# Early-fusion transformer block on one core: the first routing decision taken behind 12 images instead of 13, with three sure expert blocks instead of four

## The chip, the core and the metric

The kernel runs on one core of one Trainium2 chip. The metric is the device time of one execution in microseconds (us). The engines are named as the profile names them: PE is TensorE's matmul and PEld its weight load, DVE is VectorE, ACT is ScalarE, POOL is GpSimd, SP is SyncE, which here only issues DMAs. L12 is line 12 of the kernel whose profile is read; the changed kernel has its own line numbers.

## The reference

There are 16 images of 3 x 96 x 96 numbers and 16 texts of 77 x 256 numbers. Each image becomes 36 patches of 768 numbers, normed, projected to 256 and normed again; with a class token in front, the positions added and the text behind there are 114 tokens an image, 1,824 in all. Then

```python
h = tokens(x) ++ txt                                   # 16 x 114 x 256
h = h + attention(layernorm(h))                        # causal, 16 heads of 16
n = layernorm(h)
logits = n @ gate_w                                    # 8 experts
e = argmax(softmax(logits)); p = softmax(logits)[e]
h = h + p * (gelu(n @ w1[e] + b1[e]) @ w2[e] + b2[e])  # 256 -> 1024 -> 256
```

Every token goes through one expert alone, so the tokens have to be sorted by expert before the last line can be done densely.

## The kernel before, in words

All five engines have their own hand-written instruction stream, in order, tied together by semaphores. There is no scheduler: the order of the work is the order in which the code is written.

**Patches** (to about 46 us). Patches are transposed, projected and put in their places; the expert weights `w2` of all experts (8 MB) are loaded behind them.

**Attention steps** (46 to 197 us). `attention_steps` runs `attention(s, par)` on every engine for s = 0 to 16; steps 4 to 11 are a hardware loop of two steps a turn, the others are written out. Step s works on several images at once: scores, exponentials, transposed probabilities and the product with the values for image s (called f in the code), queries, keys and values for image s + 1 (n), softmax sums, output projection, residual and LN2 statistics for image s - 1 (b), transposition and router logits for image s - 2 (r). In one step PE goes through: scores (L1015), `normed_T` (L964), `project_qk` (L919), output projection (L1034), `find_logits` (L971), `probs_T` of head group 0 (L992), `project_v` (L925), `probs_T` of groups 1 to 3 (L992), transposition of a coming image (L911), masks (L931), softmax sums (L1072) and values (L1079). ACT goes through: copy of the normed rows (L717), exponentials of group 0 (L746), `copy_q` (L687), exponentials of groups 1 to 3 (L752), copies of the transposed probabilities of groups 0, 1 and 3 (L737), masks (L680), `copy_k` twice (L693), values (L702). DVE goes through: reciprocal of the sums (L1521), the largest scores (L1504), scaling of the output (L1530), subtraction of the largest (L1511), residual and LN2 statistics (L1567, L1575, L1586), copy of the transposed probabilities of group 2 (L1591), LN2 normalisation (L1493). POOL computes the reciprocal deviations in two operations (L518, L520). `copy_k(n, v)` writes the keys of the even heads (v = 0) or the odd heads (v = 1), the others as zeros, so that one matmul makes the scores of two heads.

**Two routings.** The experts' work is cut in blocks of 128 slots (`SLOT`), each block for one expert; there are 22 (`NBLK`). A block needs to know which tokens stand in it. Behind the first 13 images (`FIRST`) a first routing places whole blocks that are sure whatever comes later: 4 of them (`EARLY`, which follows from FIRST). Step FIRST + 1 (`choosing`, 14) picks the experts on DVE. Step FIRST + 2 (`routing`, 15) ranks the tokens on PE (`early_ranks`), turns ranks into slots on DVE between the ordinary operations, compares the slots with the numbers 0 to 127 (`find_slots`, L1441, one operation on 13 x 128 numbers) and writes `tagged1` (L1449). In the same step, after the masks and ten filler matmuls (`keep_awake`), PE waits for `tokens_tagged` and multiplies (`tell`, L957), so that each slot holds the number of its token; DVE reads it (`read_tokens`, L1454 to L1460) at the start of step 16, and POOL gathers the rows of blocks 0 and 1 (`load_block`, L575) in step 16, of blocks 2 and 3 after it. The second routing, over all 16 images, begins with the logits of image 15 and ends with `tell` at 216 us; the other 18 blocks (`LATE`) hang on it.

**Blocks** (202 us to the end). PE: `block_T` transposes the gathered rows (L1093, DVE copies them, L1626), `hidden` is the first product (L1108), `down` (L1121) or `down_whole` (L1135) the second. ACT applies gelu (L801) and splits `w2` (L791), DVE splits the activations (L1640, L1642) and `w2` (L1648) and finishes the block (L1658, L1663). SP loads the block's `w1` (1 MB) into a ring of four (`load_w1`, L451); POOL gathers four blocks ahead and scatters finished blocks (L583). After the second `tell` PE goes on with `hidden(2)`, `block_T(3)`, `down_whole(1)`, `hidden(3)`, and from there turns of `hidden`, `block_T`, `down`.

## Time and profile before

| | us |
|---|---|
| median of 3 runs | 367.11 (366.77 to 368.03) |
| the profiled execution, its own time | 366.17 |
| its span in the profile | 364.4 |
| PE busy | 337.2, 93% |
| DVE busy | 282.3, 77% |
| ACT busy | 217.5, 60% |
| POOL busy | 109.3, 30% |

The page cuts the span in 40 slices of 9.1 us. PE is busy to nine tenths or more in nearly all from the third on, with 8, 7, 8 tenths in slices 21 to 23 (182 to 210 us), where attention ends and the first blocks begin. TensorE's granted clock is full throughout. A matmul's recorded time holds its way through the array, so that two in a row overlap; the distance from start to start is what one costs.

### The profile page before, as it was taken

The page shows a single profiled execution, that of the slowest core. Times are in us where ns is not written, and L with a number is a line of the kernel's source. Part 1 is how long each engine was busy: PE and PEld are TensorE (multiplying, and loading weights), DVE is VectorE, ACT ScalarE, POOL GpSimd, SP SyncE. Part 2 cuts the span into 40 slices and gives each one's busy share as a digit, 9 for nine tenths or more (in the row PEclk, how much of TensorE's full clock was granted, in tenths as well). Part 3 has the DMA queues.
Part 4 walks back from the last instruction along what each step waited for, and adds up shares of the span by engine and source line. Part 5 has one row for each costly group of instructions (what it writes and reads, how often), then busy time and mean ns, then how long its engine had stood idle before and what let it go on. Part 6 is the DMA issues. An engine that isn't in the chain of part 4 may idle for free.

```text
span 364.4 us, 9752 instructions
## 1 busy us (share of the span) xinstructions
PE 337.2 (93%) x3329; PEld 296.5 (81%) x3329; DVE 282.3 (77%) x568; ACT 217.5 (60%) x548; POOL 109.3 (30%) x192
## 2 busy tenths in 40 slices
PE   4799999999999999999987899799999999999991
PEld 2477778887778878788865789799999999999991
DVE  1886878888888888888898466777878878878861
ACT  1463377777777777777772247546657657556540
POOL 5462522222222222230003302405225234233231
PEclk9999999999999999999999999999999999999998
DMA  7572079910000000000008698647467466562000
GB/s 189 155 218 91 23 258 351 334 63 28 28 20 22 18 24 19 25 26 27 27 28 267 196 382 283 202 154 268 166 213 253 163 241 218 169 257 87 30 3 0
DMA packets 24350, 50.35 MB, mean 138 GB/s; under 512 B 2130, under 2 KB 14587, under 8 KB 24195
## 3 DMA queue, kind: packets, MB, share of 16 engines
q1 hardware_dynamic: 20699, 41.56, 34.4%
q0 software_dynamic: 2816, 7.64, 6.2%
q10 hardware_dynamic: 808, 0.79, 0.7%
q8 instruction: 16, 0.26, 0.3%
q14 instruction: 11, 0.09, 0.1%
HBM read 43.78 MB, written 6.62 MB: 138 GB/s over the span
## 4 chain that ended last, share of the span: by engine, by line
PE 75%; DVE 7%; ACT 6%; DMA 5%; issue 4%; DVEq 0%; SPq 0%; POOL 0%; ACTq 0%; POOLq 0%
PE bank L1108 18%; PE bank L1121 14%; PE bank L919 8%; PE bank L992 7%; PE bank L1015 5%; PE bank L856 4%; PE bank L925 4%; PE bank L1034 3%; DMA rows_room<-token_rows,from_row 3%; DMA experts<-in_x_dram 2%; PE bank L1072 2%; PE bank L1135 2%; PE bank L1079 2%; ACT work L693 2%; ACT w_ring L737 2%
## 5 line engine op out<-in xcount | busy, mean ns | idle before, releaser
L1108 PE MATMUL bank<-blkT,w_ring 128*128 128x128 f32 x704 | 82.7, 275 | 0.0
L1108 PEld LDWEIGHTS bank<-blkT,w_ring 128*128 128x128 f32 x704 | 80.7, 192 | 0.1
L791 ACT ACTIVATE w_up<-experts 128x1024 fp32r x38 | 38.1, 1053 | 38.2 <-PE bank L1121 38.2
L801 ACT ACTIVATE rows_room<-bank,b1T 128x128 f32<-128x128 f32 x176 | 49.8, 366 | 15.1 <-PE bank L1108 14.5
L575 POOL DMA_INDIRECT rows_room<-token_rows,from_row x22 | 23.2, 1054 | 95.0 <-DVE blk_out L1663 89.9
L1121 PE MATMUL bank<-w_up,act_up 128*128 128x256 f32 x152 | 44.5, 293 | 1.9 <-DVE w_low L1648 1.9
L1648 DVE TENSOR_TENSOR w_low<-experts,w_up 128x1024 fp32r<-128x1024 f32 x38 | 44.7, 1218 | 0.1
L1121 PE MATMUL bank<-w_up,act_low 128*128 128x256 f32 x152 | 43.0, 283 | 0.0
L1121 PE MATMUL bank<-w_low,act_up 128*128 128x256 f32 x152 | 42.6, 280 | 0.0
L1504 DVE TENSOR_REDUCE smax<-bank 114x4 f32<-114x456 f32 x64 | 38.5, 624 | 4.5 <-PE bank L1015 4.5
L518 POOL TENSOR_TENSOR rs<-mv,eps 114x1 f32<-114x1 f32 (+1 forms) x31 | 6.0, 194 | 111.7 <-DVE mv L1586 92.3
L992 PE MATMUL bank<-ident,w_ring 114*114 114x114 f32 x256 | 33.5, 269 | 1.2 <-ACT w_ring L752 1.0
L737 ACT ACTIVATE w_ring<-bank 114x456 f32<-114x456 f32 x49 | 26.6, 548 | 11.8 <-PE bank L992 11.7
L583 POOL DMA_INDIRECT out_dram<-blk_out,to_row x22 | 27.2, 1235 | 18.3 <-DVE blk_out L1663 12.8
L1521 DVE RECIPROCAL work<-bank 128x228 f32<-128x228 f32 x16 | 25.3, 1582 | 9.4 <-PE bank L1072 9.4
L992 PEld LDWEIGHTS bank<-ident,w_ring 114*114 114x114 f32 x256 | 26.9, 138 | 6.4 <-ACT w_ring L752 2.0
L919 PE MATMUL bank<-work,attn_w 128*128 128x114 f32 x256 | 31.4, 276 | 0.0
L919 PEld LDWEIGHTS bank<-work,attn_w 128*128 128x128 f32 x256 | 29.9, 192 | 0.7 <-ACT work L676 0.4
L1121 PEld LDWEIGHTS bank<-w_up,act_up 128*128 128x128 f32 x152 | 28.6, 188 | 2.1 <-issue 2.1
L1640 DVE CAST act_up<-rows_room 128x1024 fp32r<-128x1024 f32 x19 | 13.3, 699 | 20.5 <-PE bank L1121 19.4
L1121 PEld LDWEIGHTS bank<-w_low,act_up 128*128 128x128 f32 x152 | 28.9, 190 | 0.0
L1511 DVE TENSOR_TENSOR w_ring<-bank,smax 114x456 f32<-114x456 f32 x48 | 28.6, 621 | 0.0
(181 smaller groups left out, 632.7 us busy)
## 6 DMA issues: line engine op xcount, KB each, us to landing
w_ring<-in_L_ffn_w_dram SPq DMA_DIRECT2D x22, 1024.0 KB, 5.1
experts<-in_L_ffn_w_dram SPq DMA_DIRECT2D x8, 1024.0 KB, 12.5
token_rows<-work SPq DMA_DIRECT2D x16, 228.0 KB
experts<-in_x_dram SPq DMA_DIRECT2D x3, 576.0 KB, 7.3
rows_room<-in_txt_dram SPq DMA_DIRECT2D x1, 1232.0 KB
attn_w<-in_L_ffn_b_dram SPq DMA_DIRECT2D x1, 1024.0 KB, 10.0
experts<-in_L_tok_W_proj_dram ACTq DMA_DIRECT2D x2, 384.0 KB, 5.5
experts<-in_L_attn_w_attn_dram SPq DMA_DIRECT2D x1, 768.0 KB, 4.9
```

The costliest lines, as they stand in the source:

```text
L583: pool.indirect_dma_start(out=out_rows, out_offset=bass.IndirectOffsetOnAxis(ap=to_row[:, k:k + 1].bitcast(U32), axis=0), in_=blk_out[:, k ...
L737: act.activation(probsT[:, g, :, :, :], bank[2 + g][0:T, 0:HG * T].rearrange("p (c v t) -> p c v t", c=EC, v=2), ACT.Copy).then_inc(copied, 1)
L791: act.activation(w2_up[:, part, :], w2_sb[:, bass.ds(e, 1), part, :], ACT.Copy)\
L801: ins = act.activation(actT[:, par, c, :], bank[2 * par + c // 4][:, c % 4 * 128:(c % 4 + 1) * 128], ACT.Gelu, bias=b1T[:, bass.ds(e * FC ...
L919: ins = pe.matmul(A[:, m * T:(m + 1) * T], w_attnT[:, k, m * 128:(m + 1) * 128], xnT[:, par, k, :], start=(k == 0), stop=(k == EC - 1))
L992: ins = pe.matmul(bank[2 + g][0:T, i * T:(i + 1) * T], probs[:, g, i, :], ident[0:T, 0:T], start=(i == 0), stop=(i == HG - 1), is_transpos ...
L1108: ins = pe.matmul(bank[2 * par + n][:, j * 128:(j + 1) * 128], w1_now[:, slot, c, f * 128:(f + 1) * 128], blkT[:, par, c, :], start=(c == ...
L1121: ins = pe.matmul(bank[4 + par][:, 0:E], a[:, c, :], w[:, c, :], start=(c == 0 and n == 0), stop=(c == FC - 1 and n == 2))
L1504: dve.tensor_reduce(smax[:, g, :], bank[2 + g][0:T, 0:HG * T].rearrange("p (h t) -> p h t", h=HG), AX.X, ALU.max, negate=(g == 0)).then_in ...
L1511: dve.tensor_tensor(probs[:, g, :, :], bank[2 + g][0:T, 0:HG * T].rearrange("p (h t) -> p h t", h=HG), smax[:, g, :].unsqueeze(2).to_broad ...
L1521: dve.reciprocal(rsum, OX[:, EC * T:2 * EC * T]).then_inc(rsum_done, 1)
L1648: dve.tensor_tensor(w2_low[:, part, :], w2_sb[:, bass.ds(e, 1), part, :], w2_up[:, part, :].bitcast(F32), ALU.subtract).then_inc(w2_split, 1)
```

## The change

FIRST goes from 13 to 12, and with it EARLY from 4 to 3 and LATE from 18 to 19. The choosing step is 13, the routing step 14, and the telling step 15. `early_ranks` writes to bank V instead of A, which the queries and keys of image 15 still use in step 14. `tell` of the first routing stands in step 15 after `find_logits`, `read_tokens` in step 15 between the third and fourth subtraction, the gathers of blocks 0 and 1 in step 15 of POOL, ahead of that step's reciprocal deviation. The ten filler matmuls are gone. The slots of the first routing are compared with 0 to 127 image by image: 12 operations on 128 numbers with a scalar from a new tile `own_slot`. The odd keys are written by DVE (`copy_odd_k`) in every step that has a next image, after the LN2 statistics and ahead of its copy of group 2. ACT does the exponentials of group 2 ahead of its first copy. Block 3 is now a late block: its weights, its gather and its transposition come later.

```diff
-    FIRST = 13
+    FIRST = 12
...
+    LN1_BEHIND = 3
...
-    assert EARLY == RING and LATE >= (B * T - EARLY * SLOT + X * (SLOT - 1)) // SLOT
+    assert EARLY == RING - 1 and LATE >= (B * T - EARLY * SLOT + X * (SLOT - 1)) // SLOT
...
+        own_slot = sb("own_slot", [T, FIRST])
...
             sp.dma_start(b2_bc, b2.partition_broadcast(128)).then_inc(ld_b2, 16)
-            load_w1(3)
             sp.wait_ge(blk_ex_done, 2)
             for k in range(EARLY, NBLK):
                 load_w1(k)
...
-                if isinstance(s, int) and s == B:
+                if isinstance(s, int) and s == FIRST + 3:
...
             load_block(2)
-            load_block(3)
             for par in range(2):
                 pool.wait_ge(st_x2[par], 8 * B)
             pool.wait_ge(from_row_done, 2)
+            load_block(RING - 1)
             load_block(RING)
...
                     exponentiate(1)
+                    exponentiate(2)
                     copy_pT(0)
-                    exponentiate(2)
                     exponentiate(3)
...
+                    act.wait_ge(odd_k_copied, n)
                     copy_k(n, 0)
-                    copy_k(n, 1)
...
             expert(2, 0)
+            act.wait_ge(blk_ex_done, 2)
             expert(3, 1)
-            act.wait_ge(blk_ex_done, 2)
-            with act.Fori(EARLY // 2, NBLK // 2 - 1) as i:
+            with act.Fori(RING // 2, NBLK // 2 - 1) as i:
...
                 pe.wait_ge(chosen_done, 1)
-                pe.matmul(A[0:T, 0:(FIRST + 1) * X], before[:, :], picks[:, 0:(FIRST + 1) * X], start=True, stop=False)
+                pe.wait_ge(xnT_copied, B)
+                pe.matmul(V[0:T, E:E + (FIRST + 1) * X], before[:, :], picks[:, 0:(FIRST + 1) * X],
+                          start=True, stop=False)
...
                     pe.wait_ge(q_copied, f + 1)
-                    pe.wait_ge(k_copied, 2 * f + 2)
+                    pe.wait_ge(k_copied, f + 2)
+                    if not early(f, 1):
+                        pe.wait_ge(odd_k_copied, f)
...
+                if isinstance(s, int) and s == FIRST + 3:
+                    pe.wait_ge(v_copied, f + 1)
+                    pe.wait_ge(tokens_tagged, 1)
+                    tell(V[:, 0:2 * EARLY], tagged1, FIRST, 0, 2).then_inc(tokens_ps, 1)
...
+                    if isinstance(s, int) and s == FIRST + 2:
+                        pe.wait_ge(ranks_kept, 2)
                     project_v(n, 1 - par)
...
-                    if n is None:
-                        pe.wait_ge(ranks_kept, 2)
-                        keep_awake(10, A)
-                        pe.wait_ge(tokens_tagged, 1)
-                        tell(V[:, 0:2 * EARLY], tagged1, FIRST, 0, 2).then_inc(tokens_ps, 1)
...
             hidden(2, 2)
-            block_T(3, 3)
             e = whole_expert(1)
             pe.wait_ge(early_weights, 1)
             down_whole(1, 1, e, 0)
             down_whole(1, 1, e, 1)
+            block_T(3, 3)
             hidden(3, 3)
...
+            def copy_odd_k(n):
+                dve.wait_ge(q_copied, n + 1)
+                dve.tensor_scalar(k_pair[:, :, 1, :], A[:, EC * T:2 * EC * T].rearrange("p (c t) -> p c t", c=EC),
+                                  in_pair[:, 1:2], None, ALU.mult).then_inc(odd_k_copied, 1)
...
-                if ending:
-                    dve.wait_ge(tokens_ps, 1)
-                    read_tokens(V, 0, EARLY)
...
                     subtract_largest(2)
+                    if telling:
+                        dve.wait_ge(tokens_ps, 1)
+                        read_tokens(V, 0, EARLY)
...
-                if f is not None and not routing:
+                if n is not None and f is not None:
+                    copy_odd_k(n)
+                if n is not None and f is not None:
                     dve.wait_ge(pT_ps, NG * f + 3)
...
                     cast_slots(FIRST)
+                    link(dve.tensor_copy(own_slot[:, :], slot_i[:, 0, 0:FIRST]))
                     find_blocks(in_blk1, FIRST, 0, EARLY)
-                    find_slots(0, FIRST)
+                    for b_of in range(FIRST):
+                        dve.tensor_scalar(in_slot[:, b_of, :], slot_no[:, :], own_slot[:, b_of:b_of + 1], None,
+                                          ALU.is_equal)
                     tag(tagged1, in_blk1, 0, 2).then_inc(tokens_tagged, 1)
```

What moves is seen in the order of the instructions. First DVE, the end of the routing step, from the LN2 aggregate to the next reciprocal (`own_slot` and `in_slot` are the tiles of the comparison, `pos_f`, `slot_i`, `slot_f` the slots on their way to whole numbers). Before, it is step 15:

```order
L1586 BN_AGGR mv<-six 114x2
L1417 TENSOR_REDUCE pos_f<-slot_of 114x13
...
L1435 TENSOR_TENSOR in_blk<-slot_f,blk_no 114x52
L1441 TENSOR_TENSOR in_slot<-slot_f,slot_no 114x1664
L1449 TENSOR_TENSOR tag_room<-in_blk,tags 114x13x8
L1493 TENSOR_SCALAR work<-work,mv,rs 114x256
L1454 COPY token_of<-bank 128x4
L1456 SCALAR_TENSOR_TENSOR token_of<-token_of,bank 128x4
L1460 TENSOR_SCALAR from_row<-token_of 128x4
L1521 RECIPROCAL work<-bank 128x228
```

Of the changed kernel, step 14:

```order
L1600 BN_AGGR mv<-six 114x2
L1506 TENSOR_SCALAR work<-bank,in_pair 128x2x114
L1607 COPY w_ring<-bank 114x456
L1425 TENSOR_REDUCE pos_f<-slot_of 114x12
...
L1624 CAST own_slot<-slot_i 114x12
L1443 TENSOR_TENSOR in_blk<-slot_f,blk_no 114x36
L1627 TENSOR_SCALAR in_slot<-slot_no,own_slot 114x128 x12
L1457 TENSOR_TENSOR tag_room<-in_blk,tags 114x12x6
L1501 TENSOR_SCALAR work<-work,mv,rs 114x256
L1532 RECIPROCAL work<-bank 128x228
```

The step now holds the odd keys and the copy of group 2, the one large comparison is twelve small ones, and the three operations of `read_tokens` have gone to step 15.

Second POOL at the end of attention, with the semaphores that each waits for. Before:

```order
L518 TENSOR_TENSOR rs<-mv,eps 114x1 [waits ln2_stats]
L520 TENSOR_TENSOR rs<-rs,minus_half 114x1 [waits ln2_pool]
L575 DMA rows_room<-token_rows,from_row 128x512 [waits from_row_done,st_x2_1,st_x2_0]
L575 DMA rows_room<-token_rows,from_row 128x512
L518 TENSOR_TENSOR rs<-mv,eps 114x1 [waits ln2_stats]
L520 TENSOR_TENSOR rs<-rs,minus_half 114x1 [waits ln2_pool]
L575 DMA rows_room<-token_rows,from_row 128x512 x2
L575 DMA rows_room<-token_rows,from_row 128x512 [waits from_row_done,blk_done,st_x2_1,st_x2_0]
```

Of the changed kernel:

```order
L577 DMA rows_room<-token_rows,from_row 128x512 [waits from_row_done,st_x2_1,st_x2_0]
L577 DMA rows_room<-token_rows,from_row 128x512
L520 TENSOR_TENSOR rs<-mv,eps 114x1 [waits ln2_stats]
L522 TENSOR_TENSOR rs<-rs,minus_half 114x1 [waits ln2_pool]
L520 TENSOR_TENSOR rs<-mv,eps 114x1 [waits ln2_stats]
L522 TENSOR_TENSOR rs<-rs,minus_half 114x1 [waits ln2_pool]
L577 DMA rows_room<-token_rows,from_row 128x512
L577 DMA rows_room<-token_rows,from_row 128x512 [waits from_row_done,st_x2_1,st_x2_0]
L577 DMA rows_room<-token_rows,from_row 128x512 [waits blk_done]
```

The first two gathers stand one pair of small operations earlier, and of the two behind attention the second (block 3) has got the wait for the late rows.

Third PE after the second `tell`, before (of the 16 rows of `down_whole(1)` the last stands for all):

```order
L957 MATMUL bank<-tag_room,in_slot 128x36 x16
L1108 MATMUL bank<-blkT,w_ring 128x128 x16
L1093 MATMUL bank<-ident,rows_room 128x128 x2
...
L1135 MATMUL bank<-experts,rows_room 128x256
L1108 MATMUL bank<-blkT,w_ring 128x128 x16
```

Of the changed kernel:

```order
L962 MATMUL bank<-tag_room,in_slot 128x38 x16
L1116 MATMUL bank<-blkT,w_ring 128x128 x16
...
L1143 MATMUL bank<-experts,rows_room 128x256
L1101 MATMUL bank<-ident,rows_room 128x128 x2
L1116 MATMUL bank<-blkT,w_ring 128x128 x16
```

The transposition of block 3 stands directly ahead of the product that needs it.

## Rows read from the trace of the kernel before

**Rows 1.** Stretch of blocks: busy us of PE, PEld, DVE, ACT, POOL, then granted clock.

```profile
260.00:300.00 40.00, 40.00 (x351) 40.00 (x350) 32.59 (x42) 25.02 (x60) 13.61 (x13) 1.00 0.60 212
```

**Rows 2.** PE timeline, ordinary step (start us, us, engine, line, form, count).

```profile
163.34 0.98 PE L1072 MATMUL bank<-w_ring,ones_pair 114*32 114x228 f32 x16
...
165.17 1.04 PE L1015 MATMUL bank<-work 32*114 32x228 f32 x16
...
166.14 0.42 PE L964 MATMUL bank<-ident,work 114*128 114x114 f32 x2
...
170.66 1.49 PE L992 MATMUL bank<-ident,w_ring 114*114 114x114 f32 x12
...
172.83 0.98 PE L1072 MATMUL bank<-w_ring,ones_pair 114*32 114x228 f32 x16
```

**Rows 3.** Timeline of a step in the loop, its DVE reciprocal.

```profile
126.31 1.58 DVE L1521 RECIPROCAL work<-bank 128x228 f32<-128x228 f32 x1 [0.44 <-PE bank L1072]
```

**Rows 4.** ACT timeline of the ordinary step; idle time before in brackets.

```profile
170.44 1.05 ACT L752 ACTIVATE w_ring<-w_ring 114x456 f32<-114x456 f32 x2
...
172.18 0.55 ACT L737 ACTIVATE w_ring<-bank 114x456 f32<-114x456 f32 x1 [0.25 <-PE bank L992]
...
173.79 0.77 ACT L693 ACTIVATE work<-bank,in_pair 128x228 f32<-128x228 f32 x2
```

**Rows 5.** DVE timeline of the ordinary step.

```profile
169.21 1.16 DVE L1511 TENSOR_TENSOR w_ring<-bank,smax 114x456 f32<-114x456 f32 x2
...
171.71 0.63 DVE L1591 COPY w_ring<-bank 114x456 f32<-114x456 f32 x1 [0.26 <-PE bank L992]
```

**Rows 6.** PE timeline, three transposes of head group 1 in the loop.

```profile
123.12 0.46 PE L992 MATMUL bank<-ident,w_ring 114*114 114x114 f32 x3
```

**Rows 7.** DVE timeline of the routing step.

```profile
183.36 1.58 DVE L1521 RECIPROCAL work<-bank 128x228 f32<-128x228 f32 x1 [0.19 <-PE bank L1072]
...
192.24 0.17 DVE L1425 TENSOR_SCALAR slot_i<-pos 114x13 int32<-114x13 int32 x1
192.33 0.17 DVE L1426 TENSOR_SCALAR slot_i<-pos 114x13 int32<-114x13 int32 x1
...
192.87 1.88 DVE L1441 TENSOR_TENSOR in_slot<-slot_f,slot_no 114x1664 bf16<-114x1664 bf16 x1
...
194.85 0.41 DVE L1493 TENSOR_SCALAR work<-work,mv,rs 114x256 f32<-114x256 f32 x1
...
195.90 0.17 DVE L1460 TENSOR_SCALAR from_row<-token_of 128x4 int32<-128x4 f32 x1
```

**Rows 8.** POOL timeline, end of attention.

```profile
197.04 1.23 POOL L575 DMA_INDIRECT rows_room<-token_rows,from_row  x1 [4.30 <-DVE from_row L1460]
...
201.26 0.76 POOL L520 TENSOR_TENSOR rs<-rs,minus_half 114x1 f32<-114x1 f32 x1
```

**Rows 9.** PE timeline, end of attention and first block.

```profile
195.40 0.99 PE L1072 MATMUL bank<-w_ring,ones_pair 114*32 114x228 f32 x16
...
202.10 0.44 PE L1093 MATMUL bank<-ident,rows_room 128*128 128x128 f32 x2 [1.28 <-DMA rows_room<-token_rows,from_row]
...
203.15 0.41 PE L1093 MATMUL bank<-ident,rows_room 128*128 128x128 f32 x2 [0.22 <-DVE blkT L1626]
...
203.39 1.95 PE L1108 MATMUL bank<-blkT,w_ring 128*128 128x128 f32 x16
```

**Rows 10.** PE timeline, second routing and block 3.

```profile
216.10 0.57 PE L957 MATMUL bank<-tag_room,in_slot 114*128 114x36 bf16 x16 [0.56 <-DVE tag_room L1449]
...
223.84 3.73 PE L1108 MATMUL bank<-blkT,w_ring 128*128 128x128 f32 x32
```

**Rows 11.** DVE timeline, the late rows are read.

```profile
217.22 0.18 DVE L1460 TENSOR_SCALAR from_row<-token_of 128x18 int32<-128x18 f32 x1
```

**Rows 12.** DMA issues, 219.9 to 221.2; last number: us to landing.

```profile
rows_room<-token_rows,from_row POOLq DMA_INDIRECT x1, 7.1
```

**Rows 13.** Instructions on the tile rows_room: how long gathers take.

```profile
DMA to landing us min/median/max: 3.4/3.7/7.8
```

More of the change, by code:

```diff
@@ L79, in fusion_program @@
     TELLS = RANKS + (SECOND + 1) * X
-    assert EARLY == RING and LATE >= (B * T - EARLY * SLOT + X * (SLOT - 1)) // SLOT
-    assert EARLY + LATE <= AWAY // SLOT and FIRST + 1 >= B - 2
+    assert EARLY == RING - 1 and LATE >= (B * T - EARLY * SLOT + X * (SLOT - 1)) // SLOT
+    assert EARLY + LATE <= AWAY // SLOT and FIRST + 1 >= B - LN1_BEHIND
     token_rows = nc.dram_tensor("token_rows", [B * T, 2 * E], F32)
@@ L721, in keep_ranks @@
                 act.wait_ge(early_ranks_ps, 1)
-                act.activation(count1[:, :], A[0:T, FIRST * X:(FIRST + 1) * X], ACT.Copy).then_inc(ranks_kept, 1)
-                act.activation(ranks[:, 0:FIRST, :], A[0:T, 0:FIRST * X].rearrange("p (b x) -> p b x", x=X),
+                act.activation(count1[:, :], V[0:T, E + FIRST * X:E + (FIRST + 1) * X], ACT.Copy)\
+                   .then_inc(ranks_kept, 1)
+                act.activation(ranks[:, 0:FIRST, :], V[0:T, E:E + FIRST * X].rearrange("p (b x) -> p b x", x=X),
                                ACT.Copy).then_inc(ranks_kept, 1)
```

6 lines of the change are left out of this document (4 added, 2 removed).

## The prediction

> **What bounds the kernel now.** I read the busy time by stretch first, then the timelines of one ordinary attention step, then those of the places where attention ends and where the second routing ends. In the stretch of blocks the reader is to see that PE never rests, at full granted clock [rows 1]: from block 4 on the change alters nothing there, so whatever moves the start of the blocks moves the end by as much. What has to be summed is therefore the time until `hidden(3)`, the product of the first block that the change makes a late one.
>
> An attention step is 9.49 long, from one L1072 to the next (163.34 to 172.83) [rows 2]. The reader is to see a closed ring in it. L964 starts 2.80 after L1072; the sums take 0.98 and the reciprocal behind them 1.58 [rows 2, 3], which with two hand-overs is the 2.80, so the reciprocal releases L964. From there PE works through to the last of twelve transposes, ACT copies group 3 as soon as they are there (it was idle before that), ends at 172.73, and L1072 starts at 172.83 [rows 2, 4]. The scores (L1015) do wait for ACT's second key copy, which ends at 174.56, 0.10 ahead of the next scores [rows 4]; the scores of 165.17 are the same event a step earlier [rows 2]. But those 0.3 are not on the ring: scores that start earlier only make PE wait longer for the reciprocal.
>
> **Keys and exponentials.** The change takes one of two key copies from ACT (half of 0.77) [rows 4] and gives DVE one. Its price on DVE has no row of its own; the nearest is the copy of group 2, 0.63 for 456 numbers a partition, also from PSUM [rows 5], so 228 numbers cost 0.3 to 0.6; I take 0.4, since half of the numbers are read and a part of each operation's time is fixed. In the loop DVE is idle 0.44 ahead of the reciprocal [rows 3]. Scores that end some 0.2 earlier let DVE start its maxima earlier, which pays for half. So DVE stays off the ring, with 0.2 to spare, and the key copy itself is worth nothing.
>
> The order of the exponentials can be worth a little. Groups 2 and 3 are done one after the other, 170.44 to 171.49 [rows 4]. The last four of the twelve transposes begin eight places after 170.66, about 171.5 [rows 2]: they are released just then. The twelve take 1.49 less the last one's length; with 0.26 for one that is 0.112 from start to start, while three of group 1 that wait for nothing stand 0.10 apart (0.46 for three) [rows 2, 6]. Twelve at 0.10 would save 0.16 in a step; half of it may be the hand-over between groups, which stays. I take 0.09, with 0 and 0.16 as ends. Thirteen ordinary steps: **-1.2** (0 to -2.1).
>
> **The routing step.** Before, from the reciprocal at 183.36 to the end of L1493 it is 11.9 [rows 7], against a ring of 9.49. It now stands one step earlier, so that its reciprocal starts at 183.36 - 9.49 = 173.87. To the 11.9 come the copy of group 2 (0.63) and the odd keys (0.4), which this step did not have, and 0.1 for `own_slot`; the large comparison goes, 1.88 [rows 7]; twelve small ones come. Two small operations in a row are 0.09 apart (192.24, 192.33); at the rate of the large one, 1.88 for 1,664 numbers, 128 numbers add 0.14 [rows 7]. So one costs 0.09 to 0.23, twelve 1.1 to 2.8; 128 numbers are much nearer to 13 than to 1,664, so I take 0.12, together 1.45. Sum 12.6, less 0.1 since neighbours overlap: the next reciprocal (step 15) starts at 186.4.
>
> The large comparison ran at 1.13 ns for a number [rows 7]. The Trainium skill ("VectorE: DVE Perf Modes", the table of operations and modes) says that `tensor_scalar` on bf16 in SBUF can do four elements a cycle and `tensor_tensor` two. By the page's rule the twelve would cost about the lower end; by the row's rate the forecast below would be 1.3 later. The row disagrees with the page's two a cycle (at the page's 0.96 GHz it is about one), so the rule is not simply carried over.
>
> **The step behind it** (15). In an ordinary step the last two subtractions begin at 169.21 [rows 5], 4.8 after the reciprocal (which starts as the sums end, 163.34 + 0.98 and a hand-over [rows 2]); the third is then done at 5.2 to 5.4. `tell` has been ready by then, as the tags come from the step before. The three operations of `read_tokens` take 0.5, so the rows of the early blocks are known 5.7 after 186.4, at 192.1; before it was 196.07 [rows 7]. That is four microseconds, and it is not the gain. POOL started its first gather 0.97 after the rows were known and was held for 1.23 [rows 8]. Now two gathers stand ahead of image 14's deviation: 192.1, 0.6 (between nearly nothing and 0.97), twice 1.23, then the two deviation operations, about 1.0 (the second alone 0.76) [rows 8], then DVE's normalisation 0.41: 196.6. Only then DVE takes the reciprocal of step 16. Before, it followed the sums of 195.40 [rows 9], at 196.44. So attention ends 0.15 later, though its routing was over early; POOL's gathers have taken the place of the wait for tags.
>
> What is gained is behind that: PE waited 1.28 for the gather of block 0 [rows 9], and that wait goes, less 0.2, because DVE is then still tagging weights and copies block 0 late. `hidden(0)` stands at 203.39 - 1.1 + 0.15. Together **-0.95** (-1.6 with a prompt POOL, +0.4 with comparisons at the upper end).
>
> **The late chain.** One more image in its comparison, 128 numbers at the large rate, 0.14, and some slightly longer small operations, one more ranking matmul: **+0.2**; these are on the path, since PE waits for the late tags at 216.10. Later, one more block in the tag and weight operations: **+0.1**.
>
> **Block 3** is the largest term, and against the change. Its gather can start only when the late rows are read. That ends at 217.40, 1.3 after the second `tell` (216.10) [rows 10, 11]; with 0.6 for POOL it is issued 1.9 after it. A gather issued at 220.09, into the same stream of `w1` loads, took 7.1 [rows 12]; over all it is 3.4 to 7.8, median 3.7 [rows 13]. By 7.1 block 3 lands 9.0 after the `tell`. PE comes to it, behind `hidden(2)` and `down_whole(1)`, 7.5 after it (223.84 - 216.10 less the 0.24 of the transposes, as 203.15 to 203.39) [rows 9, 10]. That is a wait of 1.5. Then the transposes, DVE's copy and the way back are bare, since nothing stands between them and `hidden(3)`: 1.05, as from 202.10 to 203.15 [rows 9], where before 0.24 stood. Sum 1.5 + 0.8 = **+2.3**. Ends: 0.8 if it lands in time; 3.4 with 7.8 and POOL's 0.97.
>
> The gather is 128 rows of 2 KB. The Trainium skill ("DMA: Bandwidth & Descriptors", anatomy of one DMA on the GpSimd path) fits such a DMA by 2.0 us plus bytes over 436 KB a microsecond, an estimate of 2.6 here; by it this term would be 0.8. The rows never show less than 3.4 and show 7.1 beside weight loads, so the sum goes by the row.
>
> **Sum**: -1.2 - 0.95 + 0.2 + 0.1 + 2.3 = +0.45. The profiled execution has 366.17, so 366.6 for its like; the median of the runs shown is 0.94 above it, which gives 367.11 + 0.45 = 367.6. A difference under 0.3%, 1.1 us, can't be told from none.
>
> **The rivals.** *Lands in time.* The gather needs 5.6 or less, or PE comes later to it. For it: the median of 3.7, and the rule of the page named above. Against it: the row at that very place. The terms then give -1.2 - 0.95 + 0.3 + 0.8 = -1.05, 366.1, and 365.2 with the full 0.16 a step.
>
> *The gather is slower still* (the other side). The weights of block 3 are now asked for at the second routing too, so that three loads of 1 MB stand in flight ahead of this gather, where the row of 7.1 had about two. If a load costs a gather half of what two cost it, (7.1 - 3.4) / 2 = 1.85, it takes 8.95 and the sum is +2.3: 369.4. This decides from a landing of 7.8 us on. Against it: the first of the three should be nearly done by then.
>
> *The odd keys make DVE the ring's limit.* Slack in the loop is 0.44, the copy up to 0.6 and the earlier scores may not help. Then each step loses some 0.1 instead of gaining 0.09: +0.45 + 1.2 + 1.3 = +2.9, 370.1. Against it: DVE waits twice in a step, for the scores too.
>
> *The first link does not come a step up in effect.* If the twelve comparisons cost 2.8, the reciprocal of step 15 starts 1.35 later and the chain through POOL with it: 368.9.
>
> **How the numbers follow.** Chances: forecast 0.41, lands in time 0.26, slower gather 0.16, keys 0.10, comparisons 0.07. The predicted time is the forecast's, 367.6. The forecast's own spread, with its terms' ends, is about 1.2 either way. The range takes in the faster rival with full exponentials, 365.2, and the slower gather, 369.4, with some margin: 365.0 to 370.1. Faster than 366.0 are half of the second case and a tenth or more of the first, and little else if some of the step's gain is larger than I think: 0.25. Slower than 368.2 are a third of the first and nearly all of the last three: 0.38. The rest, 0.37, is no change.
>
> **What would show it.** In the changed profile the steps of the loop should be 9.4 long instead of 9.5, with L1072 still released by ACT's copy. The routing step should be 12.5 from reciprocal to reciprocal. The next reciprocal but one should wait for POOL, and POOL's deviation of image 14 stand behind two gathers. PE should not wait for block 0, and should wait 1 to 2 us for block 3 and then 0.7 for its copy. Wrong would be: ring steps longer than 9.5 (keys), no wait for DMA at block 3 (lands in time), a first `hidden` later than 203.4 (comparisons or POOL).

## The result and the profile after

| | before | after |
|---|---|---|
| median of 16 runs each | 367.25 (365.81 to 369.26) | 369.23 (366.88 to 372.09) |
| the profiled execution, its own time | 366.17 | 368.27 |
| its span | 364.4 | 366.0 |
| granted clock, mean of that execution | 0.996 | 0.986 |

The changed kernel takes 1.0045 times as long (95% interval 1.0026 to 1.0064). That is slower, by about 2 us in the medians and 2.1 between the two profiled executions. The forecast of 367.6 was 1.6 too low. The marks of the prediction show where the difference stands; all are starts on PE except the last two lines.

| | before | after | difference | added by this stretch | predicted |
|---|---|---|---|---|---|
| `hidden(0)` | 203.39 | 200.37 | -3.02 | -3.02 | -2.15 |
| second `tell` | 216.10 | 213.31 | -2.79 | +0.23 | +0.2 |
| `hidden(3)` | 223.84 | 223.46 | -0.38 | +2.41 | +2.3 |
| `hidden(4)` | 230.51 | 230.22 | -0.29 | +0.09 | +0.1 |
| the next `hidden` (5) | 239.73 | 241.11 | +1.38 | **+1.67** | 0 |
| span | 364.4 | 366.0 | +1.6 | +0.2 | 0 |
| own time | 366.17 | 368.27 | +2.10 | **+0.5** | 0 |

At `hidden(4)`, where the prediction stopped counting, the changed kernel is ahead by 0.3. It loses behind that, at places that I had put down at nothing.

**The ordinary step.** PE timeline of the changed kernel, one peeled step (start us, us, engine, line, form, count; idle before in brackets), to be laid beside [rows 2]:

```profile
161.36 0.98 PE L1080 MATMUL bank<-w_ring,ones_pair 114*32 114x228 f32 x16
...
163.06 1.04 PE L1022 MATMUL bank<-work 32*114 32x228 f32 x16
164.04 0.41 PE L969 MATMUL bank<-ident,work 114*128 114x114 f32 x2
...
168.55 1.38 PE L997 MATMUL bank<-ident,w_ring 114*114 114x114 f32 x12
...
170.62 0.98 PE L1080 MATMUL bank<-w_ring,ones_pair 114*32 114x228 f32 x16
```

The step takes 9.26 instead of 9.49. Two places have become shorter. The twelve transposes (L997) take 1.38 instead of 1.49. From the sums (L1080) to L969 it is 2.68 instead of 2.80, and this is the interesting one: L969 starts 0.98 after the scores, in [rows 2] 0.97 after them. The scores simply start 0.13 sooner, 1.70 behind the sums instead of 1.83, and L969 comes with them. I had read the reciprocal as what released it. How soon L969 follows the reciprocal where it does wait for it is seen in the routing step of the same trace: the reciprocal of 184.36 ends at 185.93, L969 starts 0.06 later, and the output projection (L1041) has a wait of its own.

```profile
185.99 0.41 PE L969 MATMUL bank<-ident,work 114*128 114x114 f32 x2 [2.32 <-DVE work L1532]
187.31 1.12 PE L1041 MATMUL bank<-attn_w,work 128*114 128x256 f32 x4 [0.91 <-DVE work L1541]
```

In [rows 2] the gap is 0.18 (165.96 to 166.14), three times that: there the scores were the later of the two.

**The routing step and the one behind it.** DVE, then POOL (both timelines):

```profile
171.71 1.57 DVE L1532 RECIPROCAL work<-bank 128x228 f32<-128x228 f32 x1
...
179.90 0.42 DVE L1506 TENSOR_SCALAR work<-bank,in_pair 128x228 f32<-128x228 f32 x1
...
181.94 2.04 DVE L1627 TENSOR_SCALAR in_slot<-slot_no,own_slot 114x128 bf16<-114x128 bf16 x12
...
184.36 1.57 DVE L1532 RECIPROCAL work<-bank 128x228 f32<-128x228 f32 x1
...
189.71 0.17 DVE L1468 TENSOR_SCALAR from_row<-token_of 128x3 int32<-128x3 f32 x1
...
194.25 0.41 DVE L1501 TENSOR_SCALAR work<-work,mv,rs 114x256 f32<-114x256 f32 x1 [2.76 <-POOL rs L522]
194.58 1.57 DVE L1532 RECIPROCAL work<-bank 128x228 f32<-128x228 f32 x1
```

```profile
190.85 1.24 POOL L577 DMA_INDIRECT rows_room<-token_rows,from_row  x1 [9.98 <-DVE from_row L1468]
192.39 0.95 POOL L577 DMA_INDIRECT rows_room<-token_rows,from_row  x1 [0.30 <-issue]
...
193.65 0.57 POOL L522 TENSOR_TENSOR rs<-rs,minus_half 114x1 f32<-114x1 f32 x1
```

The routing step is 12.65 from reciprocal to reciprocal, the next one 10.22, and in it DVE waits 2.76 for POOL, whose deviation stands behind two gathers. This is as predicted (12.5 and 10.2). From one comparison to the next it is 0.16; the 115 numbers that it has more than an operation on 13 add 0.07.

**Block 3 and what is behind it.** PE timeline:

```profile
200.12 0.41 PE L1101 MATMUL bank<-ident,rows_room 128*128 128x128 f32 x2 [0.58 <-DVE blkT L1645]
200.37 1.95 PE L1116 MATMUL bank<-blkT,w_ring 128*128 128x128 f32 x16
...
213.31 0.57 PE L962 MATMUL bank<-tag_room,in_slot 114*128 114x38 bf16 x16 [0.76 <-DVE tag_room L1457]
...
222.50 0.44 PE L1101 MATMUL bank<-ident,rows_room 128*128 128x128 f32 x2 [1.51 <-DMA rows_room<-token_rows,from_row]
223.46 3.84 PE L1116 MATMUL bank<-blkT,w_ring 128*128 128x128 f32 x32 [0.52 <-DVE blkT L1645]
...
236.69 0.55 PE L1129 MATMUL bank<-w_up,act_up 128*128 128x256 f32 x1 [1.97 <-DVE w_low L1667]
...
238.53 0.41 PE L1129 MATMUL bank<-w_up,act_low 128*128 128x256 f32 x1
238.74 0.41 PE L1129 MATMUL bank<-w_up,act_up 128*128 128x256 f32 x1
...
240.75 0.28 PE L1129 MATMUL bank<-w_up,act_up 128*128 128x256 f32 x1
240.86 0.29 PE L1129 MATMUL bank<-w_low,act_up 128*128 128x256 f32 x1
...
241.11 3.73 PE L1116 MATMUL bank<-blkT,w_ring 128*128 128x128 f32 x32
```

Block 3's gather was issued at 215.41 and landed 7.0 later; PE waited 1.51 for it and 0.52 for the copy. Block 0 is not waited for. Then `down(3)` (L1129) shows something that was not on my list: its matmuls are 0.21 apart until 240, and 0.12 behind that. The 24 of them take from 236.69 to 241.11, 4.42, where they took 2.94 before (236.79 to 239.73).

The clock explains it. Busy time by stretch of the changed kernel (stretch; length, busy us of PE, PEld, DVE, ACT, POOL; granted clock; DMA share, GB/s):

```profile
184.00:186.00 2.00, 0.01 (x1) 0.01 (x1) 2.00 (x4) 0.00 (x0) 0.00 (x0) 1.00 0.14 36
...
188.00:190.00 2.00, 2.00 (x24) 1.92 (x24) 1.93 (x7) 1.14 (x3) 0.00 (x0) 0.71 0.76 276
190.00:192.00 2.00, 2.00 (x12) 1.77 (x10) 1.42 (x5) 2.00 (x5) 1.15 (x1) 0.50 0.96 389
...
234.00:236.00 2.00, 0.71 (x17) 0.47 (x13) 1.97 (x3) 1.14 (x4) 1.70 (x2) 1.00 0.38 66
236.00:238.00 2.00, 1.31 (x6) 1.35 (x7) 1.97 (x4) 0.00 (x0) 0.30 (x1) 0.65 0.96 383
238.00:240.00 2.00, 2.00 (x11) 2.00 (x11) 0.26 (x1) 0.00 (x0) 0.00 (x0) 0.50 0.70 272
```

The same stretches of the kernel before, for comparison:

```profile
184.00:186.00 2.00, 1.94 (x35) 1.59 (x32) 1.77 (x3) 0.75 (x4) 0.00 (x0) 1.00 0.39 118
...
234.00:236.00 2.00, 0.91 (x21) 0.66 (x19) 1.97 (x3) 1.14 (x4) 1.70 (x2) 1.00 0.21 55
236.00:238.00 2.00, 1.21 (x10) 1.24 (x11) 1.97 (x4) 0.00 (x0) 0.40 (x1) 1.00 0.91 324
238.00:240.00 2.00, 2.00 (x19) 2.00 (x19) 0.36 (x1) 0.00 (x0) 0.00 (x0) 1.00 0.87 342
```

Twice in the changed kernel TensorE is granted 1.2 GHz instead of 2.4 for some 3 us. Ahead of the first stretch PE had rested through 184 to 186, in the routing step (before, that time was filled). Ahead of the second it had rested for a quarter of 218 to 226, around block 3, and again in 234 to 236. It rests in 234 to 236 before the change too, and there the clock stayed full. These rows show the rests and the lower clock side by side; that the one brings the other is tested below with fillers.

### The profile page after: what moved, and what is told of

Its sections match the earlier page's. It is cut to its first block and busy times, and to the rows that moved or that the text cites. A ratio compares the mean times of both kernels' runs of the same rounds, so it can differ in the third digit from the quotient of the medians.

```text
span 366.0 us, 9752 instructions
## 1 busy us (share of the span) xinstructions
PE 336.5 (92%) x3317; PEld 299.5 (82%) x3317; DVE 286.4 (78%) x595; ACT 212.7 (58%) x533; POOL 109.3 (30%) x192
## 5 line engine op out<-in xcount | busy, mean ns | idle before, releaser
L1129 PE MATMUL bank<-w_up,act_up 128*128 128x256 f32 x152 | 45.2, 298 | 2.0 <-DVE w_low L1667 2.0
L1129 PE MATMUL bank<-w_up,act_low 128*128 128x256 f32 x152 | 43.6, 287 | 0.0
L1129 PE MATMUL bank<-w_low,act_up 128*128 128x256 f32 x152 | 43.3, 285 | 0.0
L997 PE MATMUL bank<-ident,w_ring 114*114 114x114 f32 x256 | 32.9, 273 | 0.6 <-ACT w_ring L755 0.6
L755 ACT ACTIVATE w_ring<-w_ring 114x456 f32<-114x456 f32 x48 | 27.7, 580 | 8.4 <-DVE w_ring L1525 8.1
L997 PEld LDWEIGHTS bank<-ident,w_ring 114*114 114x114 f32 x256 | 28.4, 143 | 3.5 <-ACT w_ring L755 1.0
L1129 PEld LDWEIGHTS bank<-w_up,act_up 128*128 128x128 f32 x152 | 29.4, 193 | 2.2 <-issue 2.2
L1129 PEld LDWEIGHTS bank<-w_low,act_up 128*128 128x128 f32 x152 | 29.6, 194 | 0.0
L1129 PEld LDWEIGHTS bank<-w_up,act_low 128*128 128x128 f32 x152 | 29.2, 192 | 0.0
```

Of the source, the lines that this page charges most:

```text
L755: act.activation(probs[:, g, :, :], probs[:, g, :, :], ACT.Exp).then_inc(exp_done, 1)
L997: ins = pe.matmul(bank[2 + g][0:T, i * T:(i + 1) * T], probs[:, g, i, :], ident[0:T, 0:T], start=(i == 0), stop=(i == HG - 1), is_transpos ...
L1129: ins = pe.matmul(bank[4 + par][:, 0:E], a[:, c, :], w[:, c, :], start=(c == 0 and n == 0), stop=(c == FC - 1 and n == 2))
```

## The experiments

Each ran beside the kernel before on the same chip; ratios are to that. "The changed kernel with" means one edit of it. A mark is the start of the named work on PE in the profiled execution; the same kernel's marks can move by some 0.4 from run to run (DVE's reciprocal of step 13 stands at 162.40 in the changed kernel's profile and at 162.84 in one that differs only behind it), so they say less than their digits.

**The parts of the change.** The first kernel is the one before with the two edits of the ordinary steps:

```diff
                     exponentiate(1)
+                    exponentiate(2)
                     copy_pT(0)
-                    exponentiate(2)
...
+                    act.wait_ge(odd_k_copied, n)
                     copy_k(n, 0)
-                    copy_k(n, 1)
...
+                if n is not None and f is not None:
+                    copy_odd_k(n)
```

> The kernel before with only the odd keys moved to DVE and the exponentials of group 2 put ahead; both routings stay. Theory A (the scores stand on the ring: L1015 waits for ACT's second key copy, and L964 follows the scores directly): the ring shortens by 0.12 in the loop and 0.23 in the steps written out, as between the two traces, 8 x 0.12 + 5 x 0.23 = 2.1, so 0.5 to 0.6% faster than before, about 365.2. Theory B (my prediction: keys worth nothing, exponentials 0.09 a step): 1.2 faster, 0.3%.

The second has the order of the exponentials (the first three lines) alone.

> The kernel before with only the exponentials of group 2 put ahead of the first copy. Theory A: the twelve transposes take 1.22 to 1.26 instead of 1.32 from the first to what follows, the scores still stand where ACT's second key copy lets them, the step is 0.05 to 0.10 shorter: 0.7 to 1.3 in all. Theory B: the whole of the shorter steps comes from here, 1.2 to 2.1.

The third is the opposite: the changed kernel with these edits undone, so that only the routing and block 3 are left.

> The changed kernel without the odd keys on DVE and with the exponentials in their old order: the first routing a step up and three sure blocks alone. If the steps gave 2.1, this is 2.1 slower than the changed kernel: about 371, 1.0% over before, with the first hidden 0.9 earlier than before's and a wait for block 3 of 1.5 and 0.5 behind it; if the routing step gains from a DVE without the odd keys, 0.4 less. If the loss of the changed kernel came from the odd keys on DVE, it would be no slower than the changed kernel.

| | median (runs) | ratio (95%) | `hidden(0)` | `hidden(3)` | `hidden(4)` |
|---|---|---|---|---|---|
| exponentials alone | 366.06 (12) | 0.997 (0.9944 to 0.9996) | 202.50 | 222.96 | 229.63 |
| keys and exponentials | 365.84 (12) | 0.9958 (0.9931 to 0.9984) | 200.81 | 221.27 | 227.94 |
| routing alone | 374.38 (6) | 1.0179 (1.0131 to 1.0227) | 203.89 | 227.04 | 233.81 |

The exponentials are worth 0.9 at `hidden(0)`, the keys another 1.7. The PE rows of the kernel with the exponentials alone say why:

```profile
171.92 0.98 PE L1072 MATMUL bank<-w_ring,ones_pair 114*32 114x228 f32 x16
172.69 1.00 PE L1079 MATMUL bank<-w_ring,work 114*32 114x114 f32 x32
173.74 1.04 PE L1015 MATMUL bank<-work 32*114 32x228 f32 x16
174.72 0.41 PE L964 MATMUL bank<-ident,work 114*128 114x114 f32 x2
```

and of the kernel with both:

```profile
170.86 0.98 PE L1075 MATMUL bank<-w_ring,ones_pair 114*32 114x228 f32 x16
171.63 1.00 PE L1082 MATMUL bank<-w_ring,work 114*32 114x114 f32 x32
172.56 1.04 PE L1018 MATMUL bank<-work 32*114 32x228 f32 x16
173.54 0.42 PE L965 MATMUL bank<-ident,work 114*128 114x114 f32 x2
```

With two key copies the scores follow the values (L1079) by 1.05, with one (L1082) by 0.93. In both the transposition of the normed rows stands 0.98 behind the scores. So the second copy was on the ring: from reciprocal to reciprocal a peeled step is shorter by 0.1 without it (9.27 against 9.37) and a step in the loop by 0.04 (9.38 against 9.42). By the sums of step 15 (181.28 and 180.12) the difference is 1.16, and the other 0.5 comes in the routing step and behind it.

The routing alone is far worse than the sum says: 374.4 where 1.65 above before had to be expected, 0.45 plus the 1.2 of the steps. At `hidden(0)` it is 0.5 behind the kernel before. Its clock:

```profile
190.00:192.00 2.00, 2.00 (x25) 1.92 (x24) 1.93 (x7) 0.59 (x2) 0.00 (x0) 0.69 0.87 256
192.00:194.00 2.00, 1.65 (x9) 1.28 (x8) 1.48 (x5) 1.93 (x4) 1.08 (x1) 0.50 0.96 391
...
196.00:198.00 2.00, 2.00 (x37) 1.53 (x33) 1.08 (x2) 0.00 (x0) 0.27 (x1) 0.50 0.74 244
...
200.00:202.00 2.00, 2.00 (x11) 1.60 (x10) 0.68 (x4) 1.50 (x3) 0.00 (x0) 0.75 0.07 26
```

Here the half clock lasts ten microseconds and takes the sums of step 16 from 0.98 to 1.75, and there is a second stretch at `down(3)` (0.50 in 242 to 244). They do not account for all of it. At `hidden(0)` this execution is 1.45 behind the sum and at `hidden(4)` 1.65, the second stretch costs 1.1, and then the span grows by 1.9 behind `hidden(5)` (244.48) and the time outside the span by 1.4 (the other kernels with the new routing have 0.4 there); these last two no run explains. How long the half clock lasts differs from execution to execution, and the time goes with it, though loosely. Of the changed kernel's own 16 executions the fastest, 366.88 us, has a mean clock of 0.993 and the slowest, 372.09, one of 0.968, but 368.16 and 370.42 both stand at 0.982.

**Is it the clock?** The change had also taken away ten filler matmuls (`keep_awake`). I put fillers (456 columns each) into PE's rests, 21 in steps 15 and 16 and 14 among the blocks:

```diff
+                if isinstance(s, int) and s == FIRST + 3:
+                    keep_awake(10, A)
+                if isinstance(s, int) and s == FIRST + 4:
+                    keep_awake(7, A)
                 if r is not None:
                     if b is not None:
                         pe.wait_ge(rsum_done, b + 1)
                     normed_T(r, par)
+                if isinstance(s, int) and s == FIRST + 3:
+                    keep_awake(4, A)
...
+            keep_awake(7, bank[2])
             block_T(3, 3)
+            keep_awake(2, bank[2])
             hidden(3, 3)
...
             block_T(5, 1)
+            pe.wait_ge(gelu_done, 8)
+            keep_awake(5, bank[2])
             down(3, 1)
```

> The changed kernel with filler matmuls into banks nobody reads where PE rests: 10 and 4 in step 15, 7 in step 16, 7 and 2 around the transposition of block 3, 5 ahead of the down product of block 3. Theory clock (the rests let the granted clock fall to half, which costs 1.65 at 236.7 to 240 and in other runs more): no stretch at half clock, mean clock 0.99 or more in all runs, median 1.7 to 2.5 lower, about 367. Rival (the time lost is the wait for block 3 itself, the clock only moves with it): the median stays within 0.5 of the changed kernel's 369.2.

Then those among the blocks alone, and those in the steps alone:

> The changed kernel with the filler matmuls only among the blocks: 7 and 2 around the transposition of block 3, 5 ahead of the down product of block 3. Theory clock: the first stretch at half clock (near 189 to 192) stays and costs nothing, as DVE and POOL set the pace there; the second one goes, with 1.6 us, so nearly all that e4 gained is here: median 367.1 to 367.7, 1.5 to 2 below the changed kernel. Rival (the rests in the attention steps are what costs): within 0.5 of the changed kernel.

> The changed kernel with the filler matmuls only in steps 15 and 16. Theory clock with the blocks as the costly place: the half clock at 189 to 192 goes, the one at 237 to 240 stays, median 368.5 to 369.5. Rival: all of e4's gain, about 367.

| fillers | median (12 runs each) | ratio (95%) | mean clock, median of the runs | `hidden(0)` | next `hidden(5)` |
|---|---|---|---|---|---|
| none (the changed kernel) | 369.23 | 1.0045 (1.0026 to 1.0064) | 0.979 | 200.37 | 241.11 |
| everywhere | 367.01 | 0.998 (0.9952 to 1.0008) | 0.996 | 200.79 | 239.69 |
| blocks | 367.79 | 1.0017 (0.9996 to 1.0037) | 0.982 | 200.92 | 240.14 |
| steps | 366.66 | 0.9976 (0.9954 to 0.9998) | 0.994 | 200.82 | 241.03 |

Fillers compute nothing and put work on the busiest engine, and yet they give back about 2 us. In the profile with fillers everywhere no stretch from 180 to 250 is below 1.00 (one of its 12 executions has a mean clock of 0.989, under the 0.99 expected of all), and the rival is out: the median did not stay near 369.2. The same stretches there, to be laid beside those of the changed kernel above:

```profile
236.00:238.00 2.00, 1.25 (x10) 1.28 (x11) 1.97 (x4) 0.00 (x0) 0.36 (x1) 1.00 0.95 385
238.00:240.00 2.00, 2.00 (x19) 2.00 (x18) 0.36 (x2) 0.01 (x1) 0.00 (x0) 1.00 0.74 287
```

Each set removes the half-clock stretch at its own place. My expectation of the split was wrong: I had taken the blocks' stretch as the one that costs, because in the profile the first costs nothing (from the reciprocal of step 15 to that of step 16 it is 10.22 with it and without it). But in other executions it lasts longer, and then it costs: in the reordered kernel below, whose steps are those of the changed kernel, the clock is at half from 188 to 198 and the same two reciprocals are 11.20 apart. So the fillers of the steps are worth more in the median. The gains do not add: 1.4 with the blocks' and 2.6 with the steps' alone, 2.2 with both. With the fillers of the steps, the profile still has the second stretch, its first matmul taking 0.55 where 0.36 is usual:

```profile
236.60 0.55 PE L1135 MATMUL bank<-w_up,act_up 128*128 128x256 f32 x1 [2.04 <-DVE w_low L1673]
```

**Block 3 hidden again.** The changed kernel with both halves of `down(2)` and the transposition of block 4 between `down_whole(1)` and `hidden(3)`, so that the gather of block 3 and its copy are covered:

```diff
             block_T(3, 3)
-            hidden(3, 3)
             down(2, 0, [0])
-            block_T(4, 0)
             down(2, 0, [1])
+            block_T(4, 0)
+            hidden(3, 3)
             hidden(4, 0)
```

DVE's copy of block 3 stands behind the first half of `lower_w2(2)` to match. Block 3's transposition stays behind both halves of `down_whole(1)`, not behind the first as the expectation has it.

> The changed kernel with the products behind the second routing in another order: block 3 is transposed behind the first down product of the whole expert 1, then both halves of down(2), then block 4's transposition, then hidden(3) and hidden(4); DVE splits block 2 ahead of its copy of block 3. Theory block 3 (its gather lands about 8.9 after the second tell and the transposition and copy are bare, 2.4 in all against the order before): hidden(3)'s wait of 0.5 goes, and the 1.97 ahead of down(3) go too, since DVE gets to block 4 earlier; the block after hidden(4) starts 2.5 to 3.5 earlier, without half clock another 1.6: median 364.5 to 366.7. Rival (w1's load or ACT's split of w2 is late there): gain under 1.

Measured: 366.21 (365.85 to 366.83, 12 runs), ratio 0.9961 (0.9939 to 0.9983). From `hidden(0)` to the next `hidden(5)` it takes 37.1 (201.69 to 238.78) instead of 40.7, and the clock is full among the blocks. PE still waits for the gather, but the wait ahead of `down(3)` is nearly gone:

```profile
223.71 0.44 PE L1101 MATMUL bank<-ident,rows_room 128*128 128x128 f32 x2 [1.39 <-DMA rows_room<-token_rows,from_row]
...
235.84 0.36 PE L1129 MATMUL bank<-w_up,act_up 128*128 128x256 f32 x1 [0.29 <-DVE w_low L1667]
```

So most of the 3.6 comes not from the gather: the exposed copy (0.52), the wait for DVE (1.7) and the half clock behind it (1.5). This version beats both kernels although its clock is at half from 188 to 198.

**POOL.** The changed kernel with the deviation of image 14 ahead of the gathers of blocks 0 and 1:

```diff
-                if isinstance(s, int) and s == FIRST + 3:
...
-                    load_block(0)
-                    load_block(1)
                 if b is not None:
                     pool.wait_ge(ln2_stats, b + 1)
                     rstd(mv2[:, 1 - par:2 - par, :], rs2[:, 1 - par:2 - par, :], ln2_pool, b).then_inc(ln2_rstd, 1)
+                if isinstance(s, int) and s == FIRST + 3:
...
+                    load_block(0)
+                    load_block(1)
```

> The changed kernel with the gathers of blocks 0 and 1 issued by POOL behind the reciprocal deviation of image 14 instead of ahead of it. Theory POOL (DVE waited 2.76 for that deviation, so the reciprocal of step 16 stood at 194.58 instead of 193.8, one hand-over behind the sums): hidden(0) comes 0.7 to 0.8 earlier, at about 199.6; everything behind as before, so 0.7 less, median 368.5. Rival (the gather of block 0 then lands late): hidden(0) gains nothing.

Measured: 370.34 (367.91 to 372.06, 12 runs), ratio 1.0064 (1.0039 to 1.009). A miss: nothing gained. The DVE timeline shows that the wait did go, and what took its place:

```profile
193.47 0.41 DVE L1501 TENSOR_SCALAR work<-work,mv,rs 114x256 f32<-114x256 f32 x1 [0.93 <-POOL rs L522]
195.95 1.58 DVE L1532 RECIPROCAL work<-bank 128x228 f32<-128x228 f32 x1 [2.07 <-PE bank L1080]
```

DVE waits for PE's sums, which come late because the clock was at half from 188 to 202 in that execution. With the clock held the question can be put again, below.

**Combinations.** The reordered blocks with the fillers in steps 15 and 16:

> The changed kernel with two things at once: ten, four and seven idle matmuls in TensorE's steps 15 and 16 as in the run with fillers in the steps alone (366.7 us median, clock .987 to .998), and block 3's transposition, copy and hidden layer behind both halves of down(2) as in the reordered run (366.2 us). If what holds the changed kernel back is block 3's wait (2.4 us of work, of which the reordering gave back about 2) and the half-clock stretch in steps 15 and 16, each by itself, the gains add: hidden(0) near 200.8, the next hidden(5) near 237.5 (the reordered run had 238.8 with its steps 0.9 later than here), median 364.5 to 365.5, all granted clock windows 182 to 234 full. If they are one gain counted twice (both only keep TensorE from resting), the median stays at 366.0 to 366.7.

The same with POOL's new order:

> The run before this one with POOL's rstd of image 14 ahead of the two gathers of blocks 0 and 1, so that VectorE does not wait for it in step 16 (2.8 us of wait, of which 2.2 is POOL's two gather issues). With the clock held by the fillers nothing should hide the gain now: hidden(0) 0.5 to 0.9 earlier than without it if only POOL's issues stood in the way and the gathers, issued 0.4 later, still land before hidden(0); nothing gained if the gathers' landing takes the place of the wait (hidden(0) then waits for a DMA). Median 363.8 to 365.0 against 364.5 to 365.5 without it.

And on the side of the kernel before: keys and exponentials as in the first run, and block 4 transposed ahead of `down(2)`,

```diff
             hidden(3, 3)
-            down(2, 0, [0])
             block_T(4, 0)
+            down(2, 0, [0])
             down(2, 0, [1])
```

> The kernel before with the odd keys on VectorE and the exponentials' order (365.8 us median, hidden(5) at 238.7 after a rest of TensorE ahead of it, clock at half in 234 to 240), and block_T(4) put ahead of both halves of down(2) instead of between them. If the late blocks are held by VectorE's chain (block copy, then lower_w2, then down(3)), starting it 0.8 us earlier takes up to 1.5 us off at the next hidden(5) (237.2 to 238.7), median 364.5 to 365.8. If they are held by TensorE's own work, hidden(5) stays at 238.5 to 238.9 and the median at 365.8.

and that with two fillers ahead of `down(3)` (of 456 columns; the expectation says 512):

> The run before this one with two idle matmuls of 512 columns ahead of down(3), inside TensorE's wait for the lowered weights. If the half-clock stretch behind that wait costs something (0.21 instead of 0.12 us a matmul over some 3 us), the two matmuls hold the clock: windows 234 to 240 all full, down(3) at pitch 0.12, hidden(5) 0.5 to 1.5 earlier than without them. If the rest is too short now that VectorE starts earlier, the clock is full in both and the two agree within 0.3 us.

| | median (runs) | ratio (95%) | `hidden(0)` | next `hidden(5)` |
|---|---|---|---|---|
| order, fillers | 364.49 (6) | 0.9915 (0.9896 to 0.9935) | 200.82 | 238.10 |
| order, fillers, POOL | 364.45 (6) | 0.9909 (0.9888 to 0.9929) | 199.30 | 236.63 |
| before + steps + block 4 | 363.10 (5) | 0.9863 (0.9845 to 0.988) | 201.67 | 236.58 |
| the same, two fillers | 363.32 (6) | 0.9886 (0.9866 to 0.9906) | 201.17 | 236.15 |

The reordering and the fillers nearly add up: 3.0 and 2.6 off the changed kernel's median alone, 4.7 together. They are for the most part two costs, not one. POOL's order is worth 1.1 in the profile once the clock is full (the reciprocals of steps 15 and 16 are 9.13 apart instead of 10.23, and PE's sums release the second) and 1.5 at `hidden(0)`, more than the 0.5 to 0.9 expected; but the medians are alike, so its worth over all executions stays open.

The best kernel of the study keeps the first routing behind 13 images. From `hidden(0)` to `hidden(5)` it takes 34.9, where keys and exponentials alone took 37.8. Keys and exponentials alone, PE:

```profile
234.21 0.36 PE L1124 MATMUL bank<-w_up,act_up 128*128 128x256 f32 x1 [1.87 <-DVE w_low L1658]
```

With block 4 ahead:

```profile
233.63 0.36 PE L1124 MATMUL bank<-w_up,act_up 128*128 128x256 f32 x1 [0.30 <-DVE w_low L1658]
```

The wait for DVE shrinks from 1.87 to 0.30, and the clock, at half within 234 to 240 without the edit, is full. Both the median and the mark are below what either theory had (364.5 and 237.2 at the least), as the first counted nothing for the clock. The two fillers add nothing, as the second theory had it: there is no rest left for them. Here too steps 15 and 16 have a half-clock stretch, from 189 to 195, although the ten fillers of the kernel before are in.

## Why the prediction was right in its range and wrong in its working

The measured 369.2 lies inside the range of 365.0 to 370.1, and that is luck. The range reached so far up for a slower gather, for odd keys on the ring and for dearer comparisons, and none of these came at its price. What made the kernel slower was in no case of the prediction. Nor do its chances add up: a third of the forecast's 0.41 and nearly all of the last three make about 0.45 for "slower than 368.2", not 0.38.

**Keys and exponentials: -1.2 predicted, -2.6 measured at `hidden(0)`.** The failed step is "those 0.3 are not on the ring: scores that start earlier only make PE wait longer for the reciprocal". The reciprocal ends at 165.96 [rows 2, 3], but PE is inside its sixteen scores until 166.14 [rows 2] and has nothing to wait for; with a true hand-over of 0.06 the reciprocal would have let L964 start at 166.02. Two paths meet at that point, and I had taken the one that was a little shorter for the only one. In the changed kernel they are even: the reciprocal ends at 163.98 and L969 starts at 164.04, 0.06 behind it, so that still earlier scores should gain nothing more. The exponentials alone were sized about right: 0.13 a step in the peeled steps and 0.10 in the loop, for 0.09, though the first step is 0.4 longer with them (9.36 for 8.98 from reciprocal to reciprocal), which leaves 0.9 of the 1.2. The keys, which I had put at nothing, are worth the other 1.7. DVE stayed off the ring; the odd key copy takes 0.42, as taken.

**Routing step and the one behind: right in their lengths, not shown in their sum.** 12.65 for 12.5, 10.22 for 10.2; a comparison costs 0.16 for 0.12. Against the kernel with both edits in its steps the changed one is 0.44 ahead at `hidden(0)`, where the sum has 0.95; the marks' own scatter is as large as what is missing. The prediction held a figure of two elements a cycle against the large comparison. That operation reads each slot number 128 times over (`to_broadcast`), which a plain two-tensor operation does not, so whether the figure holds here no run shows.

**Late chain and block 3: right.** 0.23 for 0.2. Block 3 costs 2.41 for 2.3, with a landing of 7.0 for 7.1, a wait of 1.51 for 1.5, and a bare copy. The Trainium skill's fit ("DMA: Bandwidth & Descriptors", anatomy of one DMA on the GpSimd path) gave an estimate of 2.6 for this landing; the trace disagrees, with 7.0 beside a stream of weight loads.

**What was missing.** The sentence "from block 4 on the change alters nothing there, so whatever moves the start of the blocks moves the end by as much" failed: from `hidden(4)` to the next `hidden` the change adds 1.67. So did reading a single execution at full clock as a property of the kernel. The change removes ten fillers and leaves PE resting 2.3 in the routing step and 2.0 around block 3. I costed these rests by their length. They also bring stretches at 1.2 GHz: 1.5 of the 2.1 in the profiled pair, and in the median about 2.2, which the fillers give back. With the fillers everywhere the changed kernel measures 367.0, inside "no difference". So the sum of the prediction, 367.6, was nearly that of the changed kernel at full clock, but with errors of both signs in it: the ring gave 1.4 more than taken, the routing 0.5 less, and 0.7 came behind `hidden(5)` and outside the span.

**A smaller one is open.** Own time less span is 1.77 before (1.79 in the median of its runs) and 2.2 in the changed kernel; it is 2.14 to 2.24 in the median of every kernel that has the new routing and 1.77 to 1.81 in every one that has not. These 0.4 us lie outside the span, where the trace shows nothing, and I have no cause to name.

Not settled either is how much the half clock costs the kernel before in its ordinary executions. Its profile has none, yet the two kernels with its routing and only shorter steps have one at `down(3)`, and its runs have clocks from 0.984 to 0.996. That fits the 0.94 by which its median exceeds its profiled time, but no run tests it: the kernel before was never run with more fillers, which might make it faster too. Nor can the mean clock be all, since its executions at 0.992 took from 366.8 to 369.3.

## What to carry to other kernels

When a chain ends with a wait, look for the second-latest path to the same instruction before calling anything "not on the ring": with the engine busy right up to it there are two of them. When an edit makes PE rest, or takes fillers away, add a term for the clock, and read it over several executions, since one profile may show none of it. And follow the wait for the engine that prepares the next operand (here DVE's lowered weights) past the stage that was changed: one transposition moved ahead took the median from 365.8 to 363.1 us, of which the profile shows 1.6 as the wait and 1.5 as the clock behind it.

## What was unexpected of the hardware

The granted clock went to half after short rests of PE, some microseconds behind them and with PE at work again. In the changed kernel a rest of 2.3 us and another of 0.9 stood ahead of it; the clock came back to full after 3 us in one execution and after ten or more in others of kernels that are alike there. The kernel before rested 1.88 ahead of `down(3)` and kept 1.00; with shorter steps in front the same rest of 1.87 was followed by 0.77 and 0.50. Matmuls that compute nothing removed the stretches in every profile where they filled the rests ahead, and paid for themselves: 35 of them made the kernel 2.2 us faster.
